# Attention with a gated FFN: heads normalised step by step in the main stage, batch 0 projected inside the last two steps

**Profile.** The page is one execution under the profiler, slowest core; times in us unless marked ns, Lnnn a source line. Parts: engine busy times, 40 slices in busy tenths (PEclk is TensorE's granted clock), DMA queues, the critical chain, the costliest instruction groups (busy, mean ns, idle before and its releaser), DMA issues.

```text
span 748.5 us, 17556 instructions
## 1 busy us (share of the span) xinstructions
PE 661.0 (88%) x7385; PEld 329.9 (44%) x7385; DVE 547.3 (73%) x919; ACT 434.5 (58%) x582; POOL 118.7 (16%) x112
## 2 busy tenths in 40 slices
PE   2579999998999999999999999999999989783697
PEld 1256633334445454554545545454554524221243
DVE  6978066644777877778777777778778787874688
ACT  4662211117786868778676777778677766692000
POOL 2665000001010201101020010102000000032300
PEclk9799999998999999999999999999999999997699
DMA  9931311220111010111101011110101121365195
GB/s 281 283 103 41 81 61 43 102 85 15 48 36 54 24 53 27 56 48 31 66 10 54 35 50 46 31 54 23 53 28 42 47 77 44 79 124 131 35 357 209
DMA packets 48181, 57.43 MB, mean 77 GB/s; under 512 B 17504, under 2 KB 24360, under 8 KB 48104
## 3 DMA queue, kind: packets, MB, share of 16 engines
q1 hardware_dynamic: 45800, 52.12, 22.8%
q10 hardware_dynamic: 2304, 4.20, 1.5%
HBM read 29.09 MB, written 9.11 MB: 51 GB/s over the span
## 4 chain that ended last, share of the span: by engine, by line
PE 65%; DVE 13%; SPq 7%; DMA 7%; issue 4%; ACT 3%; POOL 0%; POOLq 0%; ACTq 0%; DVEq 0%
PE accp L787 14%; PE fillp L727 9%; PE fillp L689 8%; PE stp L764 7%; DVE tops L1284 7%; PE stp L846 6%; PE fillp L704 6%; PE stp L927 4%; DMA sc<-inv_d 3%; PE stp L771 2%; DMA bqk<-b_qk 2%; PE fillp L738 2%; PE stp L849 2%; PE stp L826 1%; DMA wv<-w_v 1%
## 5 line engine op out<-in xcount | busy, mean ns | idle before, releaser
L1284 DVE TENSOR_REDUCE tops<-fillp 128x4 f32<-128x512 f32 x576 | 371.8, 686 | 145.8 <-PE fillp L727 103.0
L1076 ACT ACTIVATE probs<-stp,exp_scale 128x1024 f32<-128x1024 f32 (+3 forms) x384 | 328.2, 898 | 68.4 <-PE stp L771 50.6
L787 PE MATMUL accp<-probs,va 128*32 128x512 f32 (+3 forms) x1536 | 165.3, 502 | 5.5 <-DVE raw L1320 5.5
L764 PE MATMUL stp<-qks 53*128 53x512 f16 (+3 forms) x768 | 129.1, 332 | 14.5 <-ACT probs L1076 12.6
L727 PE MATMUL fillp<-qks 51*128 51x512 f16 (+3 forms) x832 | 120.2, 315 | 8.4 <-DVE tops L1284 7.1
L689 PE MATMUL fillp<-xs,wqks 128*128 128x256 f16 (+1 forms) x696 | 98.6, 293 | 5.3 <-POOL wqks L1468 5.3
L764 PEld LDWEIGHTS stp<-qks 53*128 53x128 f16 x768 | 37.8, 93 | 107.4 <-ACT probs L1076 57.8
L689 PEld LDWEIGHTS fillp<-xs,wqks 128*128 128x128 f16 x696 | 65.1, 100 | 32.0 <-issue 12.8
L727 PEld LDWEIGHTS fillp<-qks 51*128 51x128 f16 x832 | 42.2, 93 | 74.7 <-DVE tops L1284 62.4
L771 PE MATMUL stp<-maskb,identb 64*128 64x128 bf16 x1024 | 71.5, 216 | 0.0
L1449 POOL CAST pieces<-qk 128x512 f16<-128x512 f32 x32 | 19.6, 611 | 242.5 <-ACT qk L980 242.5
(11 more groups left out here) (140 smaller groups left out, 490.1 us busy)
## 6 DMA issues: line engine op xcount, KB each, us to landing
qks<-pieces SPq DMA_DIRECT2D x192, 64.0 KB
probs<-in_L_attn_hidden_states SPq DMA_DIRECT2D x5, 1024.0 KB, 10.1
g_d<-probs ACTq DMA_DIRECT2D x16, 256.0 KB, 2.0
att<-raw SPq DMA_DIRECT2D x32, 128.0 KB
sc<-inv_d SPq DMA_DIRECT2D x8, 512.0 KB
out<-probs SPq DMA_DIRECT2D x12, 256.0 KB, 3.5
wqk<-w_qk SPq DMA_DIRECT2D x8, 256.0 KB, 2.8
va<-g_d SPq DMA_DIRECT2D x2, 1024.0 KB, 18.8
```

The source lines that it names most:

```text
L764: m = pe.matmul(stp[pairs.n % 2][:, j, 0:w], k_of(u, j, ROWS_ALL, pair, kb * P, (kb + 1) * P), q_of(u, j, ROWS_ALL, pair, (c + 1) * CH - w ...
L787: m = pe.matmul(accp[VC * h:VC * (h + 1), CH - w:CH], va[b][:, kb, g * HG + h, :], probs[(exps.n // 2 - 1) % 3][:, h, 0:w], start=(kb == 0 ...
L1076: act.activation(buf[:, 2 * pair:2 * pair + 2, 0:w], stp[i % 2][:, :, 0:w], ACT.Exp, scale=exp_scale[:, 0:1]).then_inc(s_exp, 1)
L1284: dve.tensor_reduce(tops[:, at:at + CT], bank[:, :].rearrange("p (s n) -> p s n", n=P), AX.X, ALU.max)\
```

**Old kernel.**

| | before |
|---|---|
| median of three executions | 750.82 us |
| profiled execution, its own time | 750.36 us |
| its span in the profile | 748.5 us |
| TensorE matmul busy | 661.0 us (88%) |
| VectorE busy | 547.3 us (73%) |
| ScalarE busy | 434.5 us (58%) |
| GpSimd busy | 118.7 us (16%) |
| chain of waits: TensorE, VectorE, DMA and its queue | 65%, 13%, 14% |

**Computes.**

```python
def attention(xn, w_attn, b_attn, w_proj, b_proj):   # xn [2, 1024, 512], float32
    q, k, v = split(xn @ w_attn + b_attn, 3)         # 32 heads of 16
    scores = einsum('bqhd,bkhd->bhqk', q, k) / 16
    scores = where(causal, scores + alibi_bias, -inf)
    attn = softmax(scores)
    out = einsum('bhqk,bkhd->bqhd', attn, v).reshape(2, 1024, 512)
    return out @ w_proj + b_proj

xn = layernorm(x)
s = attention(xn, ...)
g = silu(ffn_with_lora(xn, ...))
return x + s * g
```

**Patch.** The sums are now handled in nine parts: after both steps of a batch in a trip, one part (8 heads, one batch) is inverted, broadcast (one DMA of 512 KB), and multiplied in the following step; only the last batch of the last trip has two parts, one for each chunk of 512 queries. GpSimd adds the bias of v and makes both float16 pieces, which take the place of `att`. `w_proj` is loaded and its bound taken in the first stage, and GpSimd splits it in the first step. x and g are loaded ahead in the last trip, and x + g * b_proj is computed beforehand (batch 0 on GpSimd, batch 1 on VectorE), so that a tile of the projection needs two operations of VectorE. The eight tiles of batch 0 are projected in 16 halves of six matmuls, one in each of the last four units of step 2 and the twelve of step 3 of the last trip. The tiles of batch 1 have a bank each; the first four are finished at once, the last four get all but the last slice of heads, and that slice when the last part is normalised.

```diff
@@ -88,13 +88,18 @@
 FIRST_MAXES = [(0, i) for i in range(NM)] + [(1, i) for i in range(HALF_M)]
 
 
-PARTS = [(1, range(DTS - 1)), (0, range(DTS)), (1, range(DTS - 1, DTS))]
-
-NORMAL_AT = {0: (0, 0), 2: (0, 1), **{CT + n: at for n, at in enumerate([(0, 2), *((1, j) for j in range(DTS))])}}
+
+PARTS = [(dt, b, 0, CHUNKS) for dt in range(DTS) for b in range(BATCH)][:-1] + [(DTS - 1, BATCH - 1, c, 1) for c in range(CHUNKS)]
+LAST = len(PARTS) - 1
 LINKS = 3
 NT = TOK // P
 QK_AT = (3, 7)
 NEG_AT = -(-NM // PER_FFN)
+INVERSE_AT, NORMAL_AT = (5, 3), (10, 6)
+INVERSE_LAST, NORMAL_LAST = 6, 9
+WP_AT = 12
+HALVES_AT = {(u, n): i for i, (u, n) in enumerate([(2, n) for n in range(8, NU)] + [(3, n) for n in range(NU)])}
+EARLY = len(HALVES_AT) // 2
@@ -345,21 +354,18 @@
...
-        invb = [[f32view(t)[:, j * SEQ:(j + 1) * SEQ] for t in pair for j in range(2)]
-                for pair in ((sc[0], sc[1]), (sc[2], sc[3]))]
-        wp = f32view(step_tiles[0]).rearrange("p (k o) -> p k o", k=KT)
-        va_t = [t[:, :, :, :].rearrange("p a b c -> p (a b c)").rearrange("p (t d) -> p t d", t=4) for t in va]
-        xt = [f32view(step_tiles[2]).rearrange("p (t d) -> p t d", t=4), probs[0], probs[1], probs[2]]
-        gt = [va_t[0], va_t[1], *(f32view(t).rearrange("p (t d) -> p t d", t=4) for t in (step_tiles[1], step_tiles[3]))]
-        y_t = [t[:, :, :].rearrange("p k n -> p (k n)") for t in (wqk[1], wv)]
-        atp = xs
-        wpp = [t.rearrange("p (k o) -> p k o", k=KT)
-               for t in (pieces[:, 0:2, :].rearrange("p a n -> p (a n)"), qk[:, :].bitcast(F16))]
-        flat = [t[:, :, :, :].rearrange("p a k n -> p (a k n)").bitcast(F32) for t in wqks]
-        spare = wqk[0][:, :, :].rearrange("p k n -> p (k n)")
-
-        sums = [flat[0][0:96, 0:256], flat[0][:, 256:512], spare[:, 0:64]]
-        inv = [flat[1][0:96, 0:256], flat[1][:, 256:512], spare[:, 64:128]]
+        invb = [f32view(sc[0])[:, b * SEQ:(b + 1) * SEQ] for b in range(BATCH)]
+        wp = f32view(sc[1]).rearrange("p (k o) -> p k o", k=KT)
+        wpp = [sc[2][:, 2 * a:2 * a + 2, :].rearrange("p a n -> p (a n)").rearrange("p (k o) -> p k o", k=KT)
+               for a in range(HALVES)]
+        atp = att[:, :, :].bitcast(F16).rearrange("p k (b c a n) -> p k b c a n", b=BATCH, c=CHUNKS, a=HALVES)
+        xs_t = xs[:, :, :, :].rearrange("p a k n -> p (a k n)").bitcast(F32).rearrange("p (i t d) -> p i t d", i=4, t=4)
+        fours = [f32view(t).rearrange("p (t d) -> p t d", t=4) for t in (sc[3], sc[1], step_tiles[0], step_tiles[1])]
+        xt = [fours[0], fours[2], xs_t[:, 1], xs_t[:, 3]]
+        gt = [fours[1], xs_t[:, 0], xs_t[:, 2], fours[3]]
+        gated = [t[:, :, :].rearrange("p k n -> p (k n)") for t in (wqk[1], wv)]
+        sums = [sums_t[:, p % 2, 0:32 * part[3]] for p, part in enumerate(PARTS)]
+        inv = [inv_t[:, p % 2, 0:32 * part[3]] for p, part in enumerate(PARTS)]
...
@@ -367,11 +373,29 @@
...
+        def part_before(trip, u):
+
+            return 2 * trip + u // 2 - 1 if u % 2 == 0 and (trip or u) else None
+
+        def add_projection_bias(engine, who, i):
+
+            nth = i % EARLY
+            if nth == 0:
+                engine.wait_ge(s_bp, 16)
+            if nth % 4 == 0:
+                engine.wait_ge(s_xg[i // 4], 32)
+            to = xt[i // 4][:, i % 4, :]
+            if nth:
+                engine.wait_ge(s_xb[who], nth)
+            engine.tensor_tensor(gated[who], gt[i // 4][:, i % 4, :], bfb[:, :], ALU.mult).then_inc(s_gated[who], 1)
+            engine.wait_ge(s_gated[who], nth + 1)
+            engine.tensor_tensor(to, to, gated[who], ALU.add).then_inc(s_xb[who], 1)
+
...
@@ -495,8 +520,47 @@
...
+            def stretches(t, p):
+
+                dt, b, c, chunks = PARTS[p]
+                at = b * SEQ + c * CH
+                return t[dt * DT_HEADS:(dt + 1) * DT_HEADS, at:at + chunks * CH]\
+                    .rearrange("h (a n) -> h a n", n=32 * chunks)
+
+            def sums_in(p):
+
+                dt, b, c, chunks = PARTS[p]
+                for k in range(c, c + chunks):
+                    sp.wait_ge(s_raw[k], 32 * (1 + STEPS * dt + 2 * (b + 1)))
+                sp.dma_start(sums[p], stretches(sums_d, p)).then_inc(s_sums, 16)
+
+            def store_inverses(p):
+                sp.wait_ge(s_inv, p + 1)
+                sp.dma_start(stretches(inv_d, p), inv[p]).then_inc(s_invst, 16)
+
+            def inverses(p):
+
+                sp.wait_ge(s_invst, 16 * (p + 1))
+                dt, b, c, chunks = PARTS[p]
+                if dt:
+                    sp.wait_ge(s_athi, 2 * (dt - 1) + b + 1)
+                    sp.wait_ge(s_atlo, 2 * (dt - 1) + b + 1)
+                src = inv_d[dt * DT_HEADS:(dt + 1) * DT_HEADS, b * SEQ + c * CH:b * SEQ + (c + chunks) * CH]
+                sp.dma_start(invb[b][:, c * CH:(c + chunks) * CH],
+                             bass.AP(tensor=src.tensor, offset=src.offset,
+                                     ap=[[TOK, DT_HEADS], [0, HD], [1, chunks * CH]])).then_inc(s_invb, 16)
+
+            def load_four(to, src, i):
+                sp.dma_start(to[i], src[i * 4 * P:(i + 1) * 4 * P, :].rearrange("(t p) d -> p t d", p=P)).then_inc(s_xg[i], 16)
+
+            def outputs(lo, hi):
+                for i in range(lo, hi):
+                    sp.wait_ge(s_res, i + 1)
+                    sp.dma_start(out[i * P:(i + 1) * P, :], xt[i // 4][:, i % 4, :]).then_inc(s_out, 16)
+
...
@@ -505,81 +569,55 @@
...
+                if p is not None:
+                    sums_in(p)
+                    if last and u == 2:
+                        store_inverses(p)
+                        inverses(p)
+                if trip == DTS - 2 and u == 3:
+                    sp.wait_ge(s_wpp, 1)
+                    for i, tiles in enumerate((8, 4, 4)):
+                        sp.wait_ge(s_gst[i], 16 * tiles)
+                    load_four(xt, x, 0)
+                    load_four(gt, g_d, 0)
+                if last and u == 1:
+                    load_four(xt, x, 1)
+                if last and u == 2:
+                    sp.wait_ge(s_v, vs.n)
+                    load_four(gt, g_d, 1)
                 store_raw(trip, u, 0)
+                if p is not None and not (last and u == 2):
+                    store_inverses(p)
                 if plan.neg:
                     neg_rows(trip, u + 1)
+                if p is not None and not (last and u == 2):
+                    inverses(p)
                 if plan.qk:
 
                     stack(trip, u + 3)
+                if trip == 0 and u == 0:
+                    sp.wait_ge(s_z, NT)
+                    sp.dma_start(bfb[:, :], row(b_proj)).then_inc(s_bp, 16)
+                if last and u == 2:
+                    for i in range(2, 4):
+                        load_four(xt, x, i)
+                        load_four(gt, g_d, i)
+                if last and u == 3:
+                    sums_in(LAST - 1)
+                    store_inverses(LAST - 1)
+                    inverses(LAST - 1)
+                    outputs(0, EARLY - 2)
+                store_raw(trip, u, 1)
...
-                    store_raw(trip, u, 1)
...
             for u in range(STEPS):
-                if u == 1:
-                    sums_in(0, 0)
-                if u == 2:
-                    sums_in(1, 2)
                 step(DTS - 1, u, True)
-                if u == 1:
-                    store_inverses(0)
-                if u == 2:
-                    store_inverses(1)
-                store_raw(DTS - 1, u, 1)
-
-                if u == 0:
-                    sp.dma_start(wp, w_proj.rearrange("(k p) o -> p k o", p=P)).then_inc(s_wp, 16)
-                if u == 1:
-                    inverses(0)
-                if u == 2:
-                    inverses(1)
-
-                    sp.wait_ge(s_z, NT)
-                    sp.dma_start(bfb[:, :], row(b_proj)).then_inc(s_bp, 16)
-                    for i, tiles in enumerate((8, 4, 4)):
-                        sp.wait_ge(s_gst[i], 16 * tiles)
-                    sp.dma_start(xt[0][:, :, :], x[0:4 * P, :].rearrange("(t p) d -> p t d", p=P)).then_inc(s_xg[0], 16)
-                    sp.dma_start(gt[0][:, :, :], g_d[0:4 * P, :].rearrange("(t p) d -> p t d", p=P)).then_inc(s_xg[0], 16)
-            sums_in(2, 4)
-            store_inverses(2)
-            inverses(2)
-            for i in range(1, 4):
-                load_xg(i)
-            for i in range(NT):
-                sp.wait_ge(s_res, i + 1)
-                sp.dma_start(out[i * P:(i + 1) * P, :], xt[i // 4][:, i % 4, :]).then_inc(s_out, 16)
+            sums_in(LAST)
+            store_inverses(LAST)
+            inverses(LAST)
+            outputs(EARLY - 2, NT)
             sp.wait_ge(s_out, 16 * NT)
...
@@ -856,6 +894,11 @@
                     qk_all(2, QK_AT.index(i))
                 if i == NEG_AT + 1:
                     neg_part(0)
+                if i == NT - 2:
+                    assert not todo
```

(267 more changed lines are left out.)

5 lines of the change are left out of this document (removed).

**Estimate beforehand.** Bound twice behind the attention: TensorE's wait for normalising, then three vector operations per tile, 70 us in all. Attention ending near 695 plus about 28 behind gives a span of 723 to 726, time 727 us, range 717 to 739.

**Effect.** Slower: a run takes 0.73% more time than it did.

The changed kernel takes 756.02 us (754.62 to 756.90) against 749.99 us of the kernel before in the same session: a ratio of 1.0073, 95% interval 1.0046 to 1.0100. It is slower by 0.7%, where faster by 3% was forecast. The profiled execution of the changed kernel took 754.62 us, the shortest of its four; its span is 752.6 us.

A forecast was written before the change was run, and what follows sets the result against it.

The forecast's parts named there:

- The tail: Behind the attention: 84 matmuls, about 19 us, over the sums' HBM trip, 12 matmuls, four tiles, store: about 28 us.
- Step 3: Last step of the attention: twelve halves add about 16 us, roughly 4 fit into idle time; it grows about 12.
- The steady steps: Attention's steady steps: one 1.2 us multiplication per part hardly shows, with TensorE busy 39 and VectorE 31 of 40 us.
- Step 2 of the last trip: Step before the last: its four halves are paid for by the projection matrix's split leaving it.
- The first stage: Stage ahead of the attention's steps: 5 us added, with the projection matrix's bound and scale taken there.
- The strongest way to the other side: Each step: x and g loads and queue waits block VectorE, TensorE; 2 to 4 us eaten: 756 us; slower 0.03.

The follow-up runs named there:

- four others with the broadcasts: Changed kernel with one edit each: w_proj loaded later, ratio 1.0042; halves four units later, 1.0043; all projection behind the attention, 1.0082; no GpSimd pieces of six parts, 1.0104.

**Why the prediction was wrong.**

**Main cause.** The forecast was 727 us with a range of 717 to 739, the measured time 756. The change takes 40 us out of the time behind the attention and adds 44 us ahead of its end. By the prediction's own terms, the 29 us between forecast and measured time are 12.9 in the steady steps and the first stage (17.9 instead of 5), 14.5 in the second half of step 2 of the last trip (instead of nothing), 1.9 behind the attention, and 0.3 less in step 3. The largest of this that an edit took away is the work on the sums spread over the steady steps: without any of it for the first six parts (no inverses, broadcasts, multiplications, pieces) the kernel took 742.45 us, 15.5 us less than the changed kernel by the ratios to the kernel before (give or take 5.3), and 1.3% less than the kernel before. Without the six broadcasts of 512 KB alone it took 747.41 us, 9.4 less (give or take 2.8).

**The tail: right.** The prediction put 28 us behind the attention, where the kernel before had 70; it is 29.9. The last sums' way through HBM was taken for 15 us; from the end of VectorE's last copy of the accumulator (726.3 us) to the landed broadcast (738.9) it took 12.6, and the multiplication and GpSimd's pieces another 4.8, so that it ends just after TensorE's other work, which stands 1.5 us.

**Step 3: right.** Twelve halves were to lengthen it by about 12 us, 16 us of matmuls less 4 that fit into idle time; it grew by 11.7. TensorE was busy for 17.3 of 20.9 us in it and is busy for all of 32.6 now: 15.3 more, and 3.6 of idle time filled.

**The steady steps: the step that failed.** The prediction said that one multiplication of 1.2 us for each part hardly shows, since VectorE is busy for 31 of 40 us, and added 5 us for these steps and the first stage together; 17.9 us were measured (3.2 in the first stage, 0.6 in step 0, 14.1 behind it). The busy share was the wrong thing to read. TensorE is busy for 39 of 40 us there and takes its banks from VectorE in order: VectorE's spare time is spent waiting for TensorE (over 90 us of it from 210 to 650 us), and what is put into its queue at a fixed place can move the next maximum, the bank and TensorE. TensorE's waits for the maxima grew from 6.6 us to 16.5, the longest from 1.1 to 2.5; without the broadcasts they are 11.9, the longest 1.2; without the parts 5.7 and 0.5. The broadcast was never priced: in the step at 402 us it took 8.6 us from issue to landing, and VectorE stood 1.27 us for it.

The clock adds to it: behind a 2.5 us wait the granted clock was 0.58 for 4 us. The table sets beside each other the stretch from the end of step 0 to the middle of the last trip's step 2, TensorE's idle time from 210 to 650 us, and an estimate of what the clock took there (for each window of 4 us the part of full speed that was not granted, times 4 us, summed):

| kernel, one profiled execution each | stretch, us | TensorE idle | lost to the clock | both |
|---|---|---|---|---|
| before | 433.1 | 23.6 | 3.4 | 27.0 |
| changed, without the six parts | 437.1 | 21.5 | 6.8 | 28.3 |
| changed, without the six broadcasts | 441.1 | 25.1 | 6.9 | 32.0 |
| changed | 447.2 | 29.2 | 8.6 | 37.8 |
| four others with the broadcasts | 449.5 to 452.7 | 26.6 to 28.0 | 13.6 to 15.3 | 40.2 to 43.3 |

Idle time and clock together follow the stretch through all eight kernels. Without the broadcasts TensorE is idle 4.1 us less and loses 1.7 less to the clock, which makes up the 6.1 us by which the stretch is shorter. The changed kernel's own profile has less clock loss than the four others that keep the broadcasts, so it shows this cost low. Part of the clock's share differs from one execution of a kernel to the next: the kernel without the parts took 737.06 us at a mean granted clock of 0.984 and 745.86 at 0.968.

**Step 2 of the last trip: failed too, and as large.** Its four halves were to be paid for by the split of the projection matrix that leaves it. What left the step gives back 1.9 us in each of its halves; the second, in which the halves of the projection stand, still grew by 14.5, the whole step by 12.6. TensorE stands 8.5 us for the pieces of batch 0's last part, whose broadcast takes 7.3 us beside a 1 MB load of g, followed by 6 us of GpSimd; the next matmuls run at half clock. With the halves begun four units later this half step was 16.4 us shorter, yet the kernel only 2.3 us faster (give or take 3.3): 12 us came back as a longer step 3 and a longer tail. With all of the projection behind the attention the time was that of the changed kernel. So these 14.5 us are where the time stands, but no edit won them back. The interleaving in this form gained nothing: the 22 us of matmuls that left the tail stand in the last two steps, which have 26 more.

**The first stage: not foreseen.** The 1 MB load of the projection matrix was put ahead of two small loads that the gate's bias product needs; TensorE waited 4.2 us there. With the load behind them that wait is gone and the first copy 2.5 us earlier.

**The strongest way to the other side** was named with 756 us: the loads of x and g and blocked queues in each step eat the gain, 2 to 4 us a step. VectorE blocked and TensorE behind it is what happened, and the time was met, but the figure in part by luck: the six steps that handle one of the first six parts grew by 1.2 to 3.9 us, 12.3 together, the rest of that stretch by 1.8, and more than that was lost in the second half of step 2 of the last trip, the only place where the loads of x and g are seen to bear on it. Slower had been given a chance of 0.03.

**Still open:** how the per-part cost without the broadcasts splits among inverses, multiplications and the small transfers; how much of the clock loss the waits cause and how much is chance; and what the interleaving would bring if VectorE and GpSimd did not add the bias terms at the same time. None was tried.

**What to carry to other kernels.**

In a stage in which one engine is busy throughout and takes its buffers in order from a second, the second engine's idle share is no room: price each insertion by the wait that it puts ahead of the next buffer, and first of all the transfer that the insertion itself waits for. Putting such an operation where its transfer has surely landed, a step later if need be, is what this suggests; it was not tried here. A saving at the end of the kernel counts only less what it adds where the same engine is already full: work that moves from a tail into a full stage can save no more than the idle time that it fills, here 3.6 us of 15.3 in step 3.

**What the runs showed of the hardware.**

An addition of 128x512 float32 from and to SBUF took VectorE 0.69 us with GpSimd idle and 1.65 us while GpSimd did additions of its own, and GpSimd's went from 1.27 to 1.60 us; VectorE's reductions out of PSUM took 686 ns on average in the kernel before and after, with 119 and 182 us of GpSimd's work in all. The Trainium skill, "SBUF — State Buffer", section "SBUF: two separate sides", states that a VectorE operation with two SBUF inputs and a GpSimd operation that reads SBUF hold a shared pair of ports for a whole instruction and exclude each other. This case's traces agree in part: with both engines at it, each starts an addition or a multiplication of this size every 1.68 us, so they hold each other up one for one; but that is less than the 0.69 and 1.27 us which the two take alone (1.96 together), so the recorded durations do not exclude each other entirely.

TensorE's granted clock was 0.51 for 5 us behind an idle time of 8.5 us (six matmuls in 2.72 us instead of 1.47), and 0.58 for 4 us behind one of 2.5 us: such a wait in a full stage costs more than its own length. In the kernel before, the granted clock was 0.57 from 478 to 482 us behind a wait of 1.05 us for ScalarE at 475.5 us and shorter ones, so short waits can do it too.
